# Rows of B and C spread by broadcasting transfers through DRAM; the folded bias summed by VectorE ahead of TensorE

## The edit

`xd` now holds 64 rows instead of 128: B, C and dt once. ScalarE stores the 32 rows of B and C to DRAM, and issues eight transfers for a chunk, each of which reads four rows (4 KB) and writes them to all 128 partitions of `bc`. The split, the picking products and the copies out of PSUM are gone. For the folded bias, VectorE first adds up the four tiles of `W_in`, each times its column of the bias; TensorE then needs one product for a column instead of four.

```diff
-BC_SEQ = sorted([(np_ + 56 + 3 * w, w, np_) for np_ in range(PAIRS) for w in range(2)])
+BC_SEQ = sorted([(np_ + 56 + 2 * w, w, np_) for np_ in range(0, PAIRS, 2) for w in range(2)])
...
     w += 2 * (AT_XP <= i < AT_XP + 4) + 2 * (i in AT_DT)
-    w += 0.5 * sum(at % SLOTS == i for at in BC_AT)
...
@@ GpSimd
                 if d == 0:
-                    pool.wait_ge(bc_done, count(s, h, 2 * PAIRS, bc_ready(np_ + 1, 0)))
+                    pool.wait_ge(b_landed[np_ // 2], count(s, h, 16, 16))
...
-                if i in (AT_SPLIT + 2, AT_SPLIT + 5):
...
-                    pool.tensor_tensor(rest, was, rest, ALU.subtract).then_inc(split, 1)
...
@@ ScalarE
-                    act.activation(xd[:, :], m_bank[in_bank(G_XP)][:, 0:T], ACT.Copy).then_inc(xd_read, 1)
-                if AT_SPLIT <= i < AT_SPLIT + SPLITS and (i - AT_SPLIT) % 3 < 2:
...
+                    act.activation(xd[:, :], m_bank[in_bank(G_XP)][0:2 * R, 0:T], ACT.Copy).then_inc(xd_read, 1)
+                    act.wait_ge(xd_read, count(s, h, 1, 1))
+                    act.dma_start(rows[h], xd[0:R, :]).then_inc(rows_stored, 16)
...
-            def read_bc(s, h, n):
-
-                np_, w = BC_ORDER[n]
+            def spread_bc(s, h, n):
+
+                _, w, np_ = BC_SEQ[n]
+                if n == 0:
+                    act.wait_ge(rows_stored, count(s, h, 16, 16))
                 if not (isinstance(s, int) and s == 0 and h == 0):
-                    act.wait_ge([bx_done, pr_done][w], count(s, h, SLOTS, np_ + 1 - PAIRS))
-                act.wait_ge(p_mm, count(s, h, GROUPS, G_BC + n + 1))
-                act.activation(bc[:, w, np_, :], m_bank[in_bank(G_BC + n)][:, :], ACT.Copy).then_inc(bc_done, 1)
+                    act.wait_ge([bx_done, pr_done][w], count(s, h, SLOTS, np_ + 2 - PAIRS))
+                first = w * NS + 2 * np_
+                src = rows[h, first:first + 4, :].rearrange("n t -> (n t)").unsqueeze(0).to_broadcast([P, 4 * T])
+                act.dma_start(bc[:, w, np_:np_ + 2, :].rearrange("p n t -> p (n t)"),
+                              src).then_inc([b_landed, c_landed][w][np_ // 2], 16)
...
@@ VectorE
+            dve.wait_ge(w_big, SP_BIG)
+            for k in range(DMT):
+                by = cols[:, C_B1 + k:C_B1 + k + 1]
+                if k == 0:
+                    dve.tensor_scalar(wsum, win[:, k, :], by, None, ALU.mult).then_inc(bias_sum, 1)
+                else:
+                    dve.wait_ge(bias_sum, k)
+                    dve.scalar_tensor_tensor(wsum, win[:, k, :], by, wsum, ALU.mult, ALU.add).then_inc(bias_sum, 1)
...
-                if d == 0:
-                    dve.wait_ge(bc_done, count(s, h, 2 * PAIRS, bc_ready(np_, 1)))
+                if d == 0 and np_ % 2 == 0:
+                    dve.wait_ge(c_landed[np_ // 2], count(s, h, 16, 16))
...
@@ TensorE
+                    pe.wait_ge(bias_sum, DMT)
                     for e in range(2 * E):
-                        for k in range(DMT):
-                            ins = pe.matmul(dst[:, e:e + 1], win[:, k, e * P:(e + 1) * P],
-                                            cols[:, C_B1 + k:C_B1 + k + 1], start=(k == 0), stop=(k == DMT - 1))
+                        ins = pe.matmul(dst[:, e:e + 1], wsum[:, e * P:(e + 1) * P], one[:, :], start=True, stop=True)
...
-            def spread(s, h, n):
...
-                    row = w * NS + 2 * np_ + a
-                    ins = pe.matmul(m_bank[in_bank(G_BC + n)][:, a * T:(a + 1) * T], pick[:, row:row + 1].to_broadcast([96, P]),
-                                    xs[0:96, :], start=True, stop=True)
-                ins.then_inc(p_mm, 1)
```

More of the change, by code:

```diff
@@ L8 @@
 F32 = mybir.dt.float32
-BF16 = mybir.dt.bfloat16
 ALU = mybir.AluOpType
@@ L53 @@
 G_XP = 14
-G_BC = G_XP + 1
-GROUPS = G_BC + 2 * PAIRS
+GROUPS = G_XP + 1
 def in_bank(n):
-    return 0 if n in (G_MEAN, G_VAR) else (n + (n < G_BC)) % 2
+    return 0 if n in (G_MEAN, G_VAR) else (n + 1) % 2
 DT_BANK = (0, 1, 1, 0)
@@ L91 @@
 AT_XD = 47
-AT_SPLIT = 48
 AT_DT = (50, 51, 13, 16)
@@ L173, in graph_mamba_program @@
 def graph_mamba_program(nc, adj_g, x_tok, x_fm, gnn_w, w_fc1, w_in_t, w_out, w_fc2_t, w_xp_t, w_dt_t,
-                        columns, ident_in, pick_in, behind_in, support, out):
+                        columns, ident_in, support, rows, out):
     n_sup = adj_g.shape[0] // 2
@@ L208, in graph_mamba_program @@
         ysb = sb("ysb", [P, E, T])
-        xd = sb("xd", [P, T])
-        xr1, xr2 = xc[:, 0, :], xc[:, 1, :]
-        xs = sb("xs", [P, T], BF16)
+        xd = sb("xd", [2 * R, T])
         spa = sb("spa", [P, 2 * T])
@@ L223, in graph_mamba_program @@
         wo = sb("wo", [P, E, F])
-        wxp = sb("wxp", [P, E, P])
-        wdt = sb("wdt", [P, DI])
+        wxp = sb("wxp", [P, E, 2 * R])
+        wdt = sb("wdt", [2 * R, DI])
         cols = sb("cols", [P, C_ALL])
@@ L231, in graph_mamba_program @@
         ones = sb("ones", [P, P])
-        pick = sb("pick", [96, R], BF16)
-        behind = sb("behind", [P, 2])
         eps = sb("eps", [P, 1])
@@ L243, in graph_mamba_program @@
         wout = bx[:, :, :].rearrange("p a t -> p (a t)").rearrange("p (k e) -> p k e", k=DMT)
+        wsum = du[:, :, :].rearrange("p e t -> p (e t)")
         wg = pr[:, 0, :].rearrange("p (f o) -> p f o", f=FH)
@@ L275, in graph_mamba_program @@
         s_stored = [sem("s_stored0"), sem("s_stored1")]
+        bias_sum = sem("bias_sum")
         fold_mm = sem("fold_mm")
@@ L283, in graph_mamba_program @@
         dt_mm = sem("dt_mm")
-        bc_done = sem("bc_done")
+        rows_stored = sem("rows_stored")
+        b_landed = [sem(f"b_landed{n}") for n in range(PAIRS // 2)]
+        c_landed = [sem(f"c_landed{n}") for n in range(PAIRS // 2)]
         ln_xc = sem("ln_xc")
@@ L297, in graph_mamba_program @@
         xd_read = sem("xd_read")
-        split = sem("split")
         x_read = sem("x_read")
@@ L321, in graph_mamba_program @@
         o_stored = sem("o_stored")
-        SP_SMALL, SP_BIG = 7 * 16, 6 * 16
-        SPLITS = 7
+        SP_SMALL, SP_BIG = 5 * 16, 6 * 16
         FOLDS = FH * 4 + E // 2 + 1
@@ L345, in _ @@
             load_x(1, 1, None)
-            sp.dma_start(pick[:, :], pick_in).then_inc(w_small, 16)
-            sp.dma_start(behind[:, :], behind_in).then_inc(w_small, 16)
             sp.dma_start(wxp[:, :, :], w_xp_t).then_inc(w_small, 16)
-            sp.dma_start(wdt[P - R:P, :], w_dt_t).then_inc(w_small, 16)
+            sp.dma_start(wdt[R:2 * R, :], w_dt_t).then_inc(w_small, 16)
             load_x(2, 0, 1)
@@ L482, in pieces @@
                     copy(head, tail).then_inc(u_hist, 1)
-                if i in (AT_SPLIT + 2, AT_SPLIT + 5):
-                    was, rest = (xd[:, :], xr1) if i == AT_SPLIT + 2 else (xr1, xr2)
-                    pool.wait_ge(split, count(s, h, SPLITS, i - AT_SPLIT))
-                    pool.tensor_tensor(rest, was, rest, ALU.subtract).then_inc(split, 1)
                 softplus(s, h, 0, i)
@@ L757, in chunk @@
                         pieces(s + h, 1 - h, i)
[L758 to L762, removed]
+                    for n in range(PAIRS):
+                        if i + SLOTS == BC_SEQ[n][0]:
+                            spread_bc(s, h, n)
+                        elif i == BC_SEQ[n][0] and following:
+                            spread_bc(s + h, 1 - h, n)
             def iteration(s, before=True, following=True):
@@ L769, in _ @@
                 pieces(0, 0, i)
-                for n in range(2 * PAIRS):
-                    if i == BC_AT[n]:
-                        read_bc(0, 0, n)
+                for n in range(PAIRS):
+                    if i == BC_SEQ[n][0]:
+                        spread_bc(0, 0, n)
             for i in range(EX_AHEAD):
@@ L901, in pieces @@
                     dve.wait_ge(p_mm, count(s, h, GROUPS, G_MEAN + 1))
-                    if not (isinstance(s, int) and s == 0 and h == 0):
-                        dve.wait_ge(split, count(s, h, SPLITS, 0))
                     m = m_bank[in_bank(G_MEAN)][:, 0:T].unsqueeze(1).to_broadcast([P, FH, T])
@@ L1112, in turn_back @@
                 elif following:
-                    pe.wait_ge(bc_done, count(s, h, 2 * PAIRS, 4 * PAIRS - 3 + k))
+                    pe.wait_ge(x_read, count(s, h, E, E + 4))
                 else:
@@ L1139, in pieces @@
                     else:
-                        pe.wait_ge(bc_done, count(s, h, 2 * PAIRS, 0))
+                        pe.wait_ge(x_read, count(s, h, E, -4))
                     pe.wait_ge(g_read, count(s, h, FH, FH))
@@ L1192, in pieces @@
                     for e in (2 * (i - AT_XP), 2 * (i - AT_XP) + 1):
-                        ins = pe.matmul(m_bank[in_bank(G_XP)][:, 0:T], wxp[:, e, :], u[:, h, e, :], start=(e == 0), stop=(e == E - 1))
+                        ins = pe.matmul(m_bank[in_bank(G_XP)][0:2 * R, 0:T], wxp[:, e, :], u[:, h, e, :], start=(e == 0), stop=(e == E - 1))
                     if i == AT_XP + 3:
@@ L1215, in dt_product @@
```

(24 more changed lines are left out.)

## The program it belongs to

```python
x = x + matmul(adj, matmul(layernorm(x), gnn_w)) + gnn_bias       # adj 8192 x 8192
h = matmul(layernorm(x), W_fc1.T) + b_fc1                          # 512 features
u, z = split(matmul(h, W_in.T))                                    # 1024 channels each
u = silu(causal_conv4(u) + conv_b)
dt, B, C = split(matmul(u, W_xproj.T), [32, 48])                   # B, C: 16 values per token
delta = softplus(matmul(dt, W_dt.T) + b_dt)
h_t = exp(delta_t * A) * h_{t-1} + (delta_t * u_t) * B_t           # 16 states per channel
y = (sum over states of h_t * C_t + u * D) * silu(z)
x = x + matmul(matmul(y, W_out.T), W_fc2.T) + b_fc2
```

## Baseline

| | before |
|---|---|
| time, median of 3 (lowest to highest) | 4651.93 us (4649.81 to 4658.04) |
| the profiled execution: its time, its span | 4642.1 us, 4640.3 us |
| TensorE (PE) busy | 4294.8 us, 93% |
| VectorE (DVE) busy | 4116.9 us, 89% |
| GpSimd (POOL) busy | 3830.2 us, 83% |
| ScalarE (ACT) busy | 3496.0 us, 75% |
| mean granted TensorE clock | 0.958 |
| DMA moved | 585.93 MB, mean 126 GB/s |
| share of 16 engines' span on the one data queue | 38.2% |

### One profiled run, no edit

The page is one execution under the profiler, slowest core; times in us unless marked ns, Lnnn a source line. Parts: engine busy times, 40 slices in busy tenths (PEclk is TensorE's granted clock), DMA queues, the critical chain, the costliest instruction groups (busy, mean ns, idle before and its releaser), DMA issues.

```text
span 4640.3 us, 86685 instructions
## 1 busy us (share of the span) xinstructions
PE 4294.8 (93%) x22400; PEld 3649.0 (79%) x22400; DVE 4116.9 (89%) x5136; ACT 3496.0 (75%) x9388; POOL 3830.2 (83%) x3211
## 2 busy tenths in 40 slices
PE   7989999999999999999999999999999999999974
PEld 6878888787888878788787878878787887878753
DVE  6029999898999989899998989999998998999999
ACT  2048878787887878788787878878787887878885
POOL 1039889888988989898898989988898988989997
PEclk9899999999999999999999999999999999999976
DMA  6444333344443334343333434333343433344300
GB/s 238 151 149 141 127 123 123 111 151 132 138 131 113 127 115 151 129 141 128 111 128 119 151 125 145 124 115 123 124 151 122 144 123 118 121 128 150 103 1 5
DMA packets 311109, 585.93 MB, mean 126 GB/s; under 512 B 34736, under 2 KB 34992, under 8 KB 309968
## 3 DMA queue, kind: packets, MB, share of 16 engines
q1 hardware_dynamic: 310480, 578.99, 38.2%
HBM read 562.08 MB, written 16.78 MB: 125 GB/s over the span
## 4 chain that ended last, share of the span: by engine, by line
PE 57%; DVE 14%; POOL 11%; issue 11%; ACT 5%; DVEq 1%; DMA 1%; ACTq 0%; POOLq 0%; SPq 0%
PE g L1074 21%; PE m L1175 9%; PE y L1094 8%; PE m L1202 8%; POOL bx L459 8%; DVE hx L860 8%; PE m L1127 3%; ACT bc L738 3%; DVE pr L869 2%; PE m L1224 2%; POOL pr L474 1%; ACT hx L605 1%; PE m L1143 1%; PE m L1119 1%; PE m L1238 1%
## 5 line engine op out<-in xcount | busy, mean ns | idle before, releaser
L860 DVE TENSOR_TENSOR_SCAN hx<-hx,bx 128x512 f32<-128x512 f32 x2048 | 2492.5, 1217 | 104.4 <-ACT hx L605 57.7
L459 POOL TENSOR_TENSOR bx<-du,bc 128x1024 f32<-128x1024 f32 x1024 | 2450.2, 2393 | 61.7 <-ACT bc L738 29.4
L1074 PE MATMUL g<-adj_sb,sup_sb 128*128 128x256 f32 x8192 | 1942.3, 382 | 2.2 <-DVE x1n L849 1.1
L605 ACT ACTIVATE hx<-delta,a_neg 128x256 f32<-128x256 f32 x4096 | 1789.8, 469 | 66.1
L1074 PEld LDWEIGHTS g<-adj_sb,sup_sb 128*128 128x128 f32 x8192 | 1510.0, 191 | 207.0 <-issue 20.6
L869 DVE TENSOR_TENSOR pr<-hx,bc 128x512 f32<-128x512 f32 x2048 | 1376.8, 672 | 112.8 <-PE y L1094 112.8
L1094 PE MATMUL y<-ident,pr 128*128 128x128 f32 x5632 | 785.8, 283 | 148.6 <-issue 73.4
L1094 PEld LDWEIGHTS y<-ident,pr 128*128 128x128 f32 x5632 | 688.6, 146 | 254.1 <-issue 109.7
L474 POOL TENSOR_TENSOR pr<-pr 128x512 f32<-128x512 f32 x640 | 813.3, 1271 | 1.3 <-DVE pr L869 1.0
L601 ACT ACTIVATE state<-hx 128x2 f32<-128x2 f32 x2044 | 338.1, 165 | 560.8 <-DVE pr L869 536.1
L1202 PE MATMUL m<-xc,wc 128*128 128x256 f32 x2048 | 486.0, 380 | 1.1 <-ACT uraw L641 1.1
(11 more groups left out here) (96 smaller groups left out, 3144.4 us busy)
## 6 DMA issues: line engine op xcount, KB each, us to landing
adj_sb<-adj_g SPq DMA_DIRECT2D x1024, 256.0 KB, 2.9
sup_sb<-support SPq DMA_DIRECT2D x1024, 256.0 KB, 3.4
delta<-x_tok SPq DMA_DIRECT2D x16, 512.0 KB, 3.7
support<-ysb SPq DMA_DIRECT2D x16, 512.0 KB, 2.9
xin<-x_fm SPq DMA_DIRECT2D x32, 256.0 KB, 2.6
out<-ob SPq DMA_DIRECT2D x32, 256.0 KB, 2.0
bc<-w_in_t SPq DMA_DIRECT2D x2, 2048.0 KB, 11.8
bx<-w_out SPq DMA_DIRECT2D x2, 1024.0 KB, 9.8
```

Of the source, the lines that this page charges most:

```text
L459: pool.tensor_tensor(bx[:, k:k + 2, :].rearrange("p s (a t) -> p (s a) t", a=2), v, bc[:, 0, np_:np_ + 2, :].rearrange("p s (a t) -> p (s ...
L605: ins = act.activation(hx_bank[i % HX_RING][:, a * T:(a + 1) * T], delta[:, d, :], ACT.Exp, scale=a_neg[:, n:n + 1])
L860: dve.tensor_tensor_scan(hx, hx, bx[:, i % BX_RING, :], 0.0, ALU.mult, ALU.add).then_inc(scan_done, 1)
L1074: ins = pe.matmul(g_bank[:, f * T:(f + 1) * T], sup_sb[:, r % RING, kt % KL * F + f * P:kt % KL * F + (f + 1) * P], adj_sb[:, r % RING, kt ...
```

## Expected

TensorE and VectorE were taken to bound the chunks together, joined by ScalarE around the chunk's edge. The sum was 4652 - 128 (chunks) - 19 (bias fold) = 4505 us, 8 times in 10 between 4420 and 4610 us.

## Measured

Slower: a run takes 0.76% more time than it did.

The changed kernel is slower: 4691.29 us (median of 7; 4673.94 to 4698.64) against 4651.01 us for the kernel before, run beside it (median of 7). The ratio is 1.0076, with an interval from 1.0058 to 1.0093. The profiled execution spans 4686.2 us; the one before spanned 4640.3 us.

A forecast was written before the change was run, and what follows sets the result against it.

The forecast's parts named there:

- The case named for the other side: At the chunk's edge: 4 MB more delay loads, eating the chunks' gain and 2 us a chunk more: 4697 us; slower 0.12.
- The path: At the chunk's edge: loads of `adj` and B's transfers delay each other; TensorE stalls on `adj`, GpSimd on B.
- The gain in the chunks: In the chunks: lighter TensorE and ScalarE cut VectorE's waits by 8 us for two chunks, 128 us in all.
- the reading: VectorE's waits over two chunks: 7.3 us for TensorE's sums, 3.6 for GpSimd's inputs, 3.4 for exponentials, 14.3 in all.
- The fold of the bias: Ahead of the chunks: TensorE's 23.8 us shrink to a quarter or less, saving about 19 us on a serial stretch.

## Looking back

### Why the prediction was wrong

The changed kernel took 0.76% more, 4691 against 4651 us. The forecast was 4505 us with a range from 4420 to 4610 us. The main cause: the transfers that write B and C to all partitions move 4 MB in about 17 us at each chunk's edge, where the loads of `adj` already need the DMA engines. The engines fill up (share 0.97 to 1.03, 350 to 407 GB/s), the loads land late (up to 14.1 instead of 6.0 us), TensorE stops in the middle of its `adj` products, and VectorE stops for the sums behind them. With the same transfers writing 16 partitions instead of 128 (thin transfers), and every issue and wait kept, the kernel took 4536 us, a ratio of 0.9764 instead of 1.0076. The bytes, with the packets that carry them, cost 145 us.

- **The step that failed** was leaving the transfers' bytes out of the sum. The prediction worked out 250 GB/s for them and set it beside 126 GB/s, the mean of the whole span, as the less likely case. The edge has to be judged by its own rows. At the place of the transfers the kernel before moved 168 GB/s over 17 us, and 256 in the fullest 8 us beside them; 168 and 250 are 418 GB/s (an estimate), already as much as the changed kernel reached in its fullest 8 us, 407. With the new places of the `adj` products the loads want more: the kernel with thin transfers moved 256 GB/s over such 17 us, some 31 of them its own thin transfers, so that loads and whole transfers together ask for some 475 (an estimate). The sum should have had this term. The case named for the other side, 4697 us, had the mechanism; that its number came within 6 us is luck in part, since its 2 us a chunk were taken from no row. It set 64 us more for all chunks, and from the first scan to the last the changed kernel took 71 us more.
- **The path** that was named was right in one half. `adj` does come late for TensorE: it waited 115 us for loads with whole transfers and 3 us with thin ones, and VectorE's waits for TensorE grew by 142 us between the two. The other half, GpSimd stopping for B, is seen (114 us of waits) but sets little of the time or none: with B's transfers two slots earlier that wait fell to 26 us and the ratio stayed at 1.0067.
- **The gain in the chunks**, put at 128 us, was too high even without the bytes. With thin transfers the stretch from the first to the last scan shrank by 87 us (4308.5 to 4221.9 us), and in the kernel before with the new fold of the bias alone it already shrank by 25.5 us (to 4283.0). That leaves some 61 us for the lighter engines (an estimate from these two runs), half of the forecast. One half of the reading held: VectorE's waits for the exponentials went from 45.5 to 2.8 us in the changed kernel. The other half didn't. The 3.6 us that were read as GpSimd's late inputs stand at the loop's jump, 46.3 us in 13 jumps; the changed kernel pauses there as long, 50.3 us in 13 jumps, and the profile names no wait for it.
- **The fold of the bias**, put at 19 us, gave 21 us ahead of the chunks. Alone it made the whole kernel 58 us faster; TensorE's wait at the loop's jump became shorter with it, and the changed kernel didn't keep this (67.0 us of that wait against 73.4 before and 30.1 with the fold alone).
- **What the prediction didn't see**: the change also took the picking products' weight out of the list that places the `adj` products, which put six more of them, 0.75 MB of loads, at the edge. With the weight, and so the old list, put back the ratio was 1.0015 instead of 1.0076. With thin transfers the same old list made the kernel slower (0.9821 against 0.9764). So the new list costs only where the loads fall behind.

That the second queue is no second set of engines is also what the Trainium skill says (DMA: Bandwidth & Descriptors, section "Issuing engines are not separate DMA queues"): transfers started from different engines run on the same 16 DMA engines and interleave. The trace agrees: with ScalarE's transfers SyncE's longest `support` load went from 6.0 to 14.1 us, and to 9.2 us with the thin ones. The same page of the Trainium skill, section "Where 436 GB/s comes from", gives 435 GB/s as the ceiling of the 16 ports through which these engines reach SBUF and about 358 GB/s as one core's limit at HBM. The changed kernel held 407 GB/s over 8 us with the engines full: below the one, above the other.

Open: no run took bytes away from the `adj` loads instead, or moved the transfers out of the edge altogether. No run separates the bytes written from those read anew from DRAM, or from the number of packets. B's bytes weren't taken away alone.

### What to carry to other kernels

Four rows, 4 KB in all, broadcast from DRAM to 128 partitions cost the DMA engines 512 KB: so much was written, and by the profile's account so much was read. Before such traffic is added, read the GB/s in the stretch where it will run, not the mean of the page, and add the new rate to it: 126 GB/s on average were 168 over the 17 us that counted, and up to 256 over 8. And when work leaves a balanced schedule, look at what the balance moves into the gap: here it was more loads, into the very slots that the new transfers filled.

### What the runs showed of the hardware that was not expected

The end of a loop's body is not free and not constant. TensorE stood for up to 6.1 us at the jump back, 73.4 us in all over the loop, in the kernel before; after the change of the fold alone, which lies outside the loop, it stood at most 2.7 us, 30.1 us in all. What sets this wasn't tried; in the kernel before, the queues that carry instructions moved 12 packets from 2195 to 2215 us, around a jump, and 3 from 2330 to 2350 us, around an edge without one. From the first scan to the last, the profiled run with the fold alone took 25.5 us less. So some 0.5% of this kernel's time came with a change elsewhere in the program.

By the profile's account, a broadcast from DRAM is read again for every partition that it is written to. The reads from HBM grew by 134 MB with 128 partitions and by 16.5 MB with 16; 256 transfers of 512 KB and of 64 KB are 134 and 16.8 MB.

A transfer of 64 KB to 16 partitions took 4.1 us to land in the median beside the loads of `adj`, and one of 512 KB 7.6 us; the shortest were 2.0 and 3.5 us.

TensorE's stop at the loop's end also cost it clock, before the change as after it. Where it was busy for 2.51 of 8 us in the kernel before, the granted clock was 0.79 of full speed over the stretch, and still 0.78 in the next 8 us, in all of which it was busy. In the changed kernel it was 0.79 where TensorE was busy for 1.12 us. At the edge inside the body, where it was busy for 4.55 us, the clock stayed at 1.00.
